# Value products of four tiles in three of twelve steps, with the side work of each step moved

**Trace summary.** How to read it: one execution, slowest core, us unless ns; L and a number is a source line. 1 busy time by engine, 2 the same in 40 slices (tenths; PEclk the granted TensorE clock), 3 DMA queues, 4 the chain that set the end, 5 groups by cost and what they waited for, 6 DMA issues and landing times.

```text
span 972.5 us, 26041 instructions
## 1 busy us (share of the span) xinstructions
PE 920.7 (95%) x10410; PEld 645.6 (66%) x10410; DVE 721.1 (74%) x1705; ACT 607.7 (62%) x1359; POOL 354.0 (36%) x317
## 2 busy tenths in 40 slices
PE   6777799999999999999999999999999998999996
PEld 3554477777777777777777777777777777555564
DVE  5657778888888888888888888888888995600023
ACT  2322477777777777777777777777777666622232
POOL 8200545554444445545555444445544200000000
PEclk9866999999999999999999999999999999999999
DMA  8738677666667777776666667777676503000001
GB/s 211 260 82 169 164 223 214 187 199 183 183 202 213 197 201 205 197 207 199 192 200 183 184 189 210 200 206 206 194 201 190 152 3 123 1 1 0 1 10 28
DMA packets 56324, 154.96 MB, mean 159 GB/s; under 512 B 23234, under 2 KB 35322, under 8 KB 53114
## 3 DMA queue, kind: packets, MB, share of 16 engines
q1 hardware_dynamic: 55820, 152.44, 55.2%
q10 hardware_dynamic: 384, 0.86, 0.3%
HBM read 110.03 MB, written 42.63 MB: 157 GB/s over the span
## 4 chain that ended last, share of the span: by engine, by line
PE 56%; DVE 30%; issue 2%; DMA 1%; ACT 1%; SPq 1%; DVEq 0%; ACTq 0%
PE ps L113 12%; DVE near_out L120 12%; PE ps L604 10%; PE ps L897 10%; PE ps L867 9%; PE ps L944 5%; DVE rec L1012 3%; PE ps L949 3%; DVE ps L978 3%; DVE cmax L123 3%; PE ps L906 3%; DVE rec L1014 2%; PE ps L598 2%; DVE xh L1019 1%; DVE rec L990 1%
## 5 line engine op out<-in xcount | busy, mean ns | idle before, releaser
L1077 ACT ACTIVATE e_sb<-ps 128x448 f32<-128x448 f32 (+1 forms) x768 | 380.5, 560 | 143.0 <-PE ps L867 95.0
L123 DVE TENSOR_REDUCE cmax<-ps 112x1 f32<-112x512 f32 x512 | 328.1, 682 | 82.4 <-PE ps L113 82.4
L113 PE MATMUL ps<-kst,qst 111*112 111x512 bf16 (+1 forms) x768 | 265.4, 390 | 8.2 <-PEq L132 2.8
L867 PEld LDWEIGHTS ps<-qst,kst 114*128 114x128 bf16 (+1 forms) x3072 | 190.3, 100 | 90.4 <-issue 47.5
L867 PE MATMUL ps<-qst,kst 114*128 114x112 bf16 (+1 forms) x3072 | 223.5, 213 | 4.7 <-ACT e_sb L1077 4.5
L120 DVE CUSTOM_DVE_ANT_0 near_out<-ps,near_nat 112x476 bf16<-112x476 f32 x256 | 154.5, 632 | 4.2 <-PE ps L113 4.2
L897 PE MATMUL ps<-e_sb,vals 128*32 128x168 f32 (+1 forms) x3072 | 149.4, 312 | 0.0
L1143 POOL TENSOR_TENSOR x_own<-x_sb,own 128x280 f32<-128x280 f32 x32 | 21.0, 656 | 328.3 <-ACT x_sb L1089 328.3
L1129 POOL TENSOR_TENSOR kpart<-k_left,kpart 128x500 bf16<-128x500 f32 x90 | 102.4, 1137 | 67.2 <-ACT k_left L1053 59.6
L113 PEld LDWEIGHTS ps<-kst,qst 111*112 111x112 bf16 x768 | 86.9, 130 | 55.5 <-issue 26.1
L897 PEld LDWEIGHTS ps<-e_sb,vals 128*32 128x32 f32 (+1 forms) x3072 | 80.2, 109 | 46.6 <-issue 39.6
(11 more groups left out here) (125 smaller groups left out, 916.1 us busy)
## 6 DMA issues: line engine op xcount, KB each, us to landing
kst<-kparts SPq DMA_DIRECT2D x192, 375.0 KB, 6.9
kparts<-kpart SPq DMA_DIRECT2D x90, 375.0 KB, 3.1
ctxt<-in_ctxT SPq DMA_DIRECT2D x31, 750.0 KB, 7.9
qst<-qslots SPq DMA_DIRECT2D x192, 28.0 KB, 7.2
qslots<-qst SPq DMA_DIRECT2D x4, 672.0 KB, 10.5
kparts<-kst SPq DMA_DIRECT2D x6, 375.0 KB, 3.3
qslots<-kst SPq DMA_DIRECT2D x24, 56.0 KB, 4.1
kst<-in_h SPq DMA_DIRECT2D x1, 1024.0 KB, 5.6
```

The source lines that it names most:

```text
L113: return nc.tensor.matmul(dst[0:TT, 0:hi - lo], m.qst[0:M_ROW, r, p, :], m.kst[0:M_ROW, r, p, lo:hi], start=True, stop=True)
L123: return nc.vector.tensor_reduce(m.cmax[:, r, c, p:p + 1], src[0:TT, 0:BOUND[c + 1] - BOUND[c]], AX.X, ALU.max)
L867: mm = nc.tensor.matmul(st_ps[0:K, w % ST_BANKS, p * TT:(p + 1) * TT], m.kst[0:AUG, u % RING, 4 * h + p, j * P:j * P + K], m.qst[0:AUG, u ...
L1077: nc.scalar.activation(e_sb[0:K, j % E_RING, h * HALF:(h + 1) * HALF], st_ps[0:K, w % ST_BANKS, 0:HALF], ACT.Exp).then_inc(s_ex, 1)
```

**Old kernel.**

- Median of 3 runs: 977.25 us (975.54 to 978.44)
- The profiled execution: its time, its span: 974.32 us, 972.5 us
- TensorE busy in the span: 920.7 us (95%)
- VectorE, ScalarE, GpSimd busy: 721.1 us (74%), 607.7 us (62%), 354.0 us (36%)
- Mean granted TensorE clock: 0.977
- One batch of the loop, 500.00 to 522.13 us: length: 22.13 us
- In it busy: TensorE, VectorE, ScalarE, GpSimd: 22.04, 19.44, 16.67, 10.50 us
- In it: granted clock, share of the DMA engines: 1.00, 0.69
- After the loop, 820 to 973 us: TensorE busy: 142.95 of 153 us

**Reference program.**

```python
B, T, D = query_states.shape          # 32, 56, 128
S = key_value_states.shape[1]         # 1500
q = shape(query_states @ wq, T)
k = shape(key_value_states @ wk, S)
v = shape(key_value_states @ wv, S)
bias = compute_bias(rel_bias, T, S)
scores = jnp.einsum('bhtd,bhsd->bhts', q, k) + bias
weights = jax.nn.softmax(scores, axis=-1)
attn = jnp.einsum('bhts,bhsd->bhtd', weights, v)
attn = jnp.transpose(attn, (0, 2, 1, 3)).reshape(B, T, D)
return attn @ wo
```

**Patch.** Values are multiplied four tiles at a time, in steps 1, 5 and 9, where they were multiplied two at a time in every odd step, and the ring of exponentials has six places in place of four. The side work (MISC) and VectorE's normalising (NM, REC_A, REC_B, XH) get other steps. The chunks of maxima, two a step before, come one, two or three a step (MANY), and the rule by which one chunk was carried into the next step is gone. One DMA issue of query rows moves ahead of two of key rows.

```diff
-E_RING = 4
+E_RING = 6
+VT = 4
...
-        PAIRED = ST // 2
+        QUADS = ST // VT
         NMT = M0 + 1
-        MISC = {8: ("v", 0, 2), NMT: ("nmt", 0, 1), 10: ("v", 1, 2), 0: ("k", 0, 3), 1: ("v", 2, 1),
-                3: ("k", 1, 3), 5: ("k", 2, 3), 7: ("den", 0, -1)}
-        LATE, AT_ONCE = (1, 3, 5), (0, 2)
-        NM, REC_A, REC_B, XH = M0 - 1, 8, 9, 11
+        MISC = {0: ("k", 0, 3), 2: ("v", 2, 1), 3: ("den", 0, -1), 4: ("k", 1, 3), 7: ("k", 2, 3),
+                NMT: ("nmt", 0, 1), 10: ("v", 0, 2), 11: ("v", 1, 2)}
+        LATE, AT_ONCE = (7,), (3, 4)
+        MANY = {8: 2, 9: 1, 10: 3, 11: 2, 0: 3, 1: 1, 2: 3, 3: 3, 4: 2, 5: 1, 6: 2, 7: 1}
+        NM, REC_A, REC_B, XH = M0 - 1, 4, 5, 9
...
-            for i in range(2):
-                lag, n = (1, 2 * (j + ST - M0) + i) if j < M0 else (2, 2 * (j - M0) + i)
+            lag = 1 if j < M0 else 2
+            first = sum(MANY[(M0 + i) % ST] for i in range((j - M0) % ST))
+            for n in range(first, first + MANY[j]):
                 if live(g, u + lag):
                     yield lag, n, n // PAIRS, n % PAIRS
...
-            def value_pair(g, u, t):
+            def value_tiles(g, u, t):
...
-                wait(pe, s_ex, 2 * (n * ST + t + 2))
+                wait(pe, s_ex, 2 * (n * ST + t + VT))
...
-                for j in (t, t + 1):
+                for j in range(t, t + VT):
...
-                    chunks = max_order(g, u, j)
+                    chunks = list(max_items(g, u, j))
...
-                    pv = (g, u - 1, ST - 2) if j == 1 else (g, u, j - 3)
-                    if j % 2 and live(g, pv[1]):
-                        value_pair(*pv)
+                    pv = (g, u - 1, ST - VT) if j == 1 else (g, u, j - VT - 1)
+                    if j % VT == 1 and live(g, pv[1]):
+                        value_tiles(*pv)
...
-                    for lag, n, c, p in reduce_order(g, u, j):
+                    for lag, n, c, p in max_items(g, u, j):
...
-                        wait(act, s_pv, b * PAIRED + j // 2 - 1)
+                        if b * ST + j >= E_RING:
+                            act.wait_ge(s_pv, (b * ST + j - E_RING) // VT + 1)
...
                         stack_k(sp, d, m, u + 2, m.s_kl[(u + 2) % RING], part)
-                    stack_q(sp, d, m, b + 2, u + 2, s_q[(u + 2) % RING], range(1, SLOTS))
+                        if part == 0:
+                            stack_q(sp, d, m, b + 2, u + 2, s_q[(u + 2) % RING], range(1, SLOTS))
```

More of the change, by code:

```diff
@@ L800, in cross_attention_and_feed_forward_block @@
         CHUNKS = PAIRS * NCH
-        PROJECT = {(B - 1, 2): 0, (B - 1, 4): 1, (B, 1): 2}
-        PAIRED = ST // 2
+        PROJECT = {(B - 1, 2): 0, (B - 1, 6): 1, (B, 1): 2}
+        QUADS = ST // VT
         NMT = M0 + 1
-        MISC = {8: ("v", 0, 2), NMT: ("nmt", 0, 1), 10: ("v", 1, 2), 0: ("k", 0, 3), 1: ("v", 2, 1),
-                3: ("k", 1, 3), 5: ("k", 2, 3), 7: ("den", 0, -1)}
-        LATE, AT_ONCE = (1, 3, 5), (0, 2)
-        NM, REC_A, REC_B, XH = M0 - 1, 8, 9, 11
+        MISC = {0: ("k", 0, 3), 2: ("v", 2, 1), 3: ("den", 0, -1), 4: ("k", 1, 3), 7: ("k", 2, 3),
[3 more added lines that the diff above has]
+        NM, REC_A, REC_B, XH = M0 - 1, 4, 5, 9
         def max_items(g, u, j):
-            for i in range(2):
-                lag, n = (1, 2 * (j + ST - M0) + i) if j < M0 else (2, 2 * (j - M0) + i)
+            lag = 1 if j < M0 else 2
+            first = sum(MANY[(M0 + i) % ST] for i in range((j - M0) % ST))
+            for n in range(first, first + MANY[j]):
                 if live(g, u + lag):
                     yield lag, n, n // PAIRS, n % PAIRS
[L816 to L829, removed]
         def misc_user(g, u, j):
@@ L835, in misc_user @@
                 user = None
-            if (u, j) == (FIRST + 1, 2):
+            if (u, j) == (FIRST + 1, 3):
                 user = ("k", 0, 3)
@@ L978, in iteration @@
                             nc.vector.tensor_tensor(t, t, near, ALU.add).then_inc(s_nb, 1)
-                    if (u, j) == (B - 1, 6):
+                    if (u, j) == (B - 1, 7):
                         for grp in range(2):
@@ L1086, in iteration @@
                     if j == 1 and live(g, u - 1):
-                        act.wait_ge(s_pv, b * PAIRED)
+                        act.wait_ge(s_pv, b * QUADS)
                         wait(act, s_ro, b - 1)
```

**Estimate beforehand.** The prediction took TensorE's queue as the limit: 0.7 saved on groups + 0.4 on a wait - 0.3 of new waits = 0.8 us a batch, 26 us over 32 batches, 977 - 26 = 951 us. Range: 941 to 967, 8 times in 10.

**Effect.** Change in run time: -3.2%.

The kernel after takes 945.75 us (median of four runs, 943.24 to 947.43), the kernel before 976.39 us (974.55 to 978.44) in the same comparison. The ratio is 0.9684, with a 95% interval of 0.9652 to 0.9715: faster by about 30.6 us.

The account below looks back on a forecast made before the run.

Parts of the forecast that it names:

- What bounds the kernel: Batch loop: TensorE's queue sets the time, busy 22.04 of 22.13 us a batch; VectorE with 19.44 us is next.
- Three groups fewer, 0.7 us: Value products: six groups a batch become three; entering and leaving a group costs 0.23 us, so 0.7 us a batch saved.
- The wait of step 1, 0.4 us: Scores after the bias add: 0.82 us against 0.39 elsewhere, TensorE awaiting an exponential; most of this 0.4 us should go.
- New waits, 0.3 us: Around the maximum's transposition and five steps with three chunks for VectorE: an estimated 0.3 us a batch added.
- Times 32: Whole batch loop: the net saving of 0.8 us a batch holds over all 32 batches, 26 us.
- The other side: Three-chunk steps: VectorE falls behind, TensorE waits about 0.65 us in two; +0.6 us a batch, 996 us; slower given 0.07.

**Why the prediction was right, and where its terms were off.**

The main cause of the 30.6 us is that every batch now passes only three times, not six, from products over the array's width to value products in column groups, at 0.27 us a passage, and that the side work was at the same time spread so that TensorE does not wait instead. At that price three passages are 0.81 us of the 1.16 a batch; 0.43 is a wait of step 1 that went, and the difference is new waits. Neither half does it alone: the longer groups in the old places cost 25 us (1001.6 us), the new places with the old groups cost 21 us (997.1 us). The two together save 1.16 us a batch where their separate effects, 0.70 us more each, would add up to 1.40 us more.

- **What bounds the kernel.** The forecast took TensorE's own queue as the limit of a batch. That held: after the change it is busy for 21.31 of 21.31 us, and its share of the chain that ended last rose from 56% to 84%. The length of a batch before was read wrongly, 22.13 us, since the two ends of that stretch were not at the same place in a batch; a once-a-batch instruction gives 22.47.
- **Three groups fewer, 0.7 us.** Right in mechanism, too small in size. Priced from columns at 0.23 us a group, it measured 0.27 where a group of four was cut into two of two with a chunk of maxima between, which makes 0.81 us for three. With the two halves back to back the kernel took 944.0 us, as the change does, and with a product of 24 columns between them the step was not longer: the price is that of the passage. The Trainium skill, TensorEngine Tiling (Array Packing), Key Properties, says that changing the tiling mode drains TensorE; the 0.27 us that a passage took here agrees with that.
- **The wait of step 1, 0.4 us.** Right: 0.82 us of scores became 0.39. The reasons given were the normalising moved out of the last step and the value projections moved into steps 10 and 11. With the normalising alone put back into the last step the scores took 0.59 us, so it accounts for 0.20 of the 0.43. The other 0.23 was not taken apart: with the longer groups in the old places, moving the projections into steps 10 and 11 cut these scores from 0.97 to 0.53 us, but in the change two reciprocals (1.20 and 0.84 us of VectorE) left steps 8 and 9 as well, which the forecast did not name.
- **New waits, 0.3 us.** They are there, and about as large, but as a balance the term was over-sized, and it missed most. The forecast saw three chunks in five steps; they stand in four (0, 2, 3 and 10). In the trace after, the second value projection starts 0.11 us late, since the shared bank is still being copied, and runs 0.10 longer, the three chunks of step 10 take 0.70 us where 0.60 is the undisturbed size, and the scores of step 9 and the chunks of step 3 are late by 0.04 each: 0.39 in all. What the forecast left out is that waits of before went as well (two chunks in step 10 took 0.55 us and take 0.40 undisturbed). On balance 0.81 + 0.43 - 1.16 = 0.08 us was added; that figure leans on three times the 0.27, and not every wait that went was traced.
- **Times 32.** The sum was multiplied by all 32 batches. The saving was there in 28 of them (32.2 us); the last ones and what follows took 5.1 us longer in the profiled executions. About half of that goes with TensorE's clock: after the change the mean granted clock between 765 and 785 us was 0.83, part of it at the lower of its two levels (1.2 instead of 2.4 GHz), and the 32 records of one group's first products took 2.05 us there that take 1.35 in the loop. In the same stretch the clock was 1.00 before the change. It was 1.00, too, in the changed kernel with each group cut into two adjoining halves, and there the end took 214.1 us instead of 216.7. Just ahead of the stretch's value products TensorE had waited 1.09 us for VectorE in this run and in that of the change, so why the clock fell in one of them stays open. The other half is about the size of longer waits: TensorE waits 7.6 us in the end with the adjoining halves and 7.0 with the change, against 5.5 before, and 1.7 of either are for VectorE's maximum, for which it did not wait before. The too small sum and the too large number of batches partly cancelled, which was luck: 26 us were forecast, 27.0 us lie between the profiled spans and 30.6 between the medians. The profiled execution after was the slowest of its four (947.43 us against 943.24 to 946.48).
- **The other side.** The rival was that VectorE falls behind in steps with three chunks. It is real, but not here: with groups of two in the new places TensorE waits 0.44 us in step 10 for a reduction, itself behind the normalising product of 1.33 us, and 0.37 in step 2 for the exponential behind the late bias add. In the change the longer group of step 1 covers that.

**What to carry to other kernels.**

Where TensorE changes between products over its whole width and products in 32-column groups, price the change from start to start (0.27 us here for in and out) and gather the small products as far as the buffers allow. Gathering them emptied other steps here, and the short steps made waits of up to 0.55 us for an exponential: move the remaining work in the same change, because each half measured alone was a loss. Read the length of a loop's turn from an instruction that runs once in it, not from two points that look alike.

**What the hardware showed that was not expected.**

VectorE's product of two SBUF tiles for the normalising takes 0.44 us in step 11 and 1.02 us in step 9. Timeline of VectorE and GpSimd after:

```profile
514.29 1.15 POOL L1118 TENSOR_TENSOR kpart<-k_left,kpart 128x500 bf16<-128x500 f32 x1 [1.82 <-ACT k_left L1041]
514.74 1.02 DVE L978 TENSOR_TENSOR rec<-x_own,rec 128x280 f32<-128x280 f32 x1
515.67 0.64 DVE L121 CUSTOM_DVE_ANT_0 near_out<-ps,near_nat 112x476 bf16<-112x476 f32 x1
```

and with the normalising back in step 11, where GpSimd has finished at 500.32:

```profile
499.18 1.14 POOL L1124 TENSOR_TENSOR kpart<-k_left,kpart 128x500 bf16<-128x500 f32 x1
...
500.49 0.44 DVE L978 TENSOR_TENSOR rec<-x_own,rec 128x280 f32<-128x280 f32 x1
```

In the first the product begins 0.45 us into a GpSimd subtraction that ends at 515.44, and ends 0.32 us after it; it takes 1.02 us in 28 of the 32 batches. With groups of two in the new places it begins 0.12 us into such a subtraction, takes 1.33 us and ends 0.31 us after it. So when it ends is set by the end of the subtraction, not by its own start. The Trainium skill, SBUF — State Buffer, Who interferes with whom, says that a VectorE instruction with two SBUF inputs contends with a GpSimd instruction that reads SBUF, and that the order of issue decides which of two contending instructions blocks; the 1.02 and 1.33 against 0.44 us, with VectorE the later, agree. The move to step 9 so cost VectorE 0.58 us of busy time a batch, and it still paid, since it left the last step.
